# Norm pieces, choice and positions at later units, 39 tile places, and tile 0 multiplied inside the last body, in a one-layer language model tower

## The chip, the cores and the metric

The kernel runs on one core of one Trainium2 chip. The metric is device time of one execution in microseconds, the median of three runs. A trace is one profiled execution; its times count from the span's start.

## The reference, cut to what matters

Eight sequences of 512 tokens pass an embedding, one attention layer of 16 heads and one layer of eight experts, each token going to one expert.

```python
h = tok_embedding(x)                                   # 8 x 512 x 256, float32
h = h + attn(layernorm(h))                             # rope, causal softmax, W_o
n = layernorm(h)
chosen = argmax(n @ gate_w.T, axis=-1)                 # one of 8 experts a token
h = h + n + einsum('bsh,efh->bsef', n, expert_w)[chosen]
```

## The kernel before, in words

Every engine (`pe` is TensorE, `dve` VectorE, `act` ScalarE, `pool` GpSimd, `sp` SyncE) runs a program written out by hand: `start`, then `body(s, first, last)` for each of the eight sequences, then `end`. Engines meet only at semaphores, and the order inside a body is a list of conditions on the step `t`.

A body has 44 steps: four groups `g` of four heads, 11 units `k` each, `t = 11 g + k`. At a step TensorE multiplies one unit of pass 2 (`pass2_unit`, transposed scores of this sequence, L1151) and one unit of pass 1 (`pass1_unit`, scores for the row maxima, L1133 with the causal mask at L1131 and L1136), which runs 18 units (`LEAD`) ahead and so crosses into the next sequence. ScalarE takes the exponential of the pass 2 unit (`exp_unit`, L567) into one of eight places of `probs`, GpSimd masks its diagonal (`mask_unit`, L441), and VectorE takes the maximum of the pass 1 unit (`maximum`, L726). Pass 1 has three PSUM banks, so its unit of step `t` waits for the maximum of step `t - 3`.

The products with V (`pv`, L1170) of a group come by key block: block 1 at k = 6, block 2 at k = 10, blocks 3 and 4 at k = 2 and 3 of the next group. At k = 3 ScalarE copies the group's output (`out_T`), VectorE splits the maxima of the group that pass 1 has ended into three bfloat16 parts (`split_max`, L736 to L742); TensorE turns the parts (`turn_max`, L1106), ScalarE copies them (`max_row`), and SyncE writes them into the stacked queries for pass 2. The output is turned back (`turn_out`, L1113) and divided by the row sums (`divide`, L749 and L755).

Between these steps stands the rest of the layer for three sequences: for `n` (two ahead) the front norm in eleven pieces (`front_norm`, pieces 0 to 10; 0 to 3 statistics, 4 the aggregates L675, 5 to 9 an inverse root in small dependent instructions L678 to L690, 10 four scalings L697); for `f` (one ahead) projections (`project_qk`, `tokens_by`, L1076 and L1084), rope and the stacked parts; for `b` (one behind) output projection and residual (`residual`), the back norm in the same eleven pieces (`back_norm`), the choice of the expert (`choose`, L816 to L828), ranks of the tokens within their expert (`ranks`, TensorE, L1201), their places in the expert's list (`positions`, VectorE, L834 to L850) and the scatter of the rows to these places (`route`, GpSimd, L458). M0 and M1 are two PSUM banks that these small products share in turn. In the first body GpSimd also adds the identity to the expert weights (`add_identity`, L449).

Tokens of one expert fill tiles of 128 rows. The first `NA` tiles hold rows of the first seven sequences; VectorE computes where they are in the last body (`first_tiles`, L956 to L994, step 26). After the last body (`end`) each tile is loaded (SyncE, ring of `RT` = 10 places), turned (`turn_tile`, L1399), copied (`tile_T`), multiplied (`expert_tile`, L1412), added (`tile_sum`, L1023) and scattered to the output (`scatter`, GpSimd, L503). In between the last sequence gets its last heads, logits, norm, choice and positions, and four routes stand behind the seventh scatter (`ROUTED_AFTER` = 7); the tiles from `NA` on need them. A tile's load waits until the scatter ten tiles before has landed.

## Time and profile before

| what | value |
|---|---|
| time, median of three (lowest, highest) | 604.76 us (601.42, 606.49) |
| profiled execution, own time | 604.47 us |
| its span | 602.7 us |
| mean granted TensorE clock | 0.957 of full |
| busy: TensorE, VectorE, GpSimd, ScalarE | 511.1, 429.8, 327.8, 282.8 us |

The own time of the profiled execution is 1.8 us more than its span. Busy times are sums over the whole span; what holds a stage is read from the waits in it. A granted clock of 1.00 is the upper of TensorE's two levels (2.4 GHz), 0.50 the lower (1.2 GHz).

### The profile page before, as it was taken

To read this page: it belongs to the slowest core of one execution; us is meant where nothing else is said; L and a number is where in the kernel's file an instruction comes from. 1 tells how busy PE (TensorE), PEld (TensorE's weight loads), DVE (VectorE), ACT (ScalarE), POOL (GpSimd) and SP (SyncE) were. 2 spreads that over 40 slices of the span, in tenths; PEclk is the share of its full clock that TensorE was granted. 3 is DMA by queue.
4 is the path that set the end of the run, shared out by engine and by line. 5 is a ranking of instruction groups with operands and counts; after the bars stand their busy time and mean duration, and the time that the engine had idled before them with its cause. 6 is when DMAs were issued, how large, how long until landed. Compare 5 with 4: busy or idle time off the path is not lost.

```text
span 602.7 us, 11654 instructions
## 1 busy us (share of the span) xinstructions
PE 511.1 (85%) x3516; PEld 277.0 (46%) x3516; DVE 429.8 (71%) x1208; ACT 282.8 (47%) x537; POOL 327.8 (54%) x534
## 2 busy tenths in 40 slices
PE   0646979799989998999899999999999896896992
PEld 0322445345544554455445544554455452474761
DVE  3487776768886897689878977898778879274221
ACT  0030465447454755475557545755565554622220
POOL 4600388438745864486558555825672524437772
PEclk9976999899999998999999989999999997998897
DMA  5024432203230323032313331223132347547880
GB/s 136 16 83 130 161 81 79 62 1 82 79 112 33 83 79 107 29 82 78 106 40 80 83 99 35 80 73 114 28 85 73 103 71 143 162 140 233 283 275 4
DMA packets 48171, 57.59 MB, mean 96 GB/s; under 512 B 8801, under 2 KB 38912, under 8 KB 47976
## 3 DMA queue, kind: packets, MB, share of 16 engines
q1 hardware_dynamic: 40510, 41.36, 25.8%
q0 software_dynamic: 6016, 14.05, 6.4%
q10 hardware_dynamic: 1584, 1.44, 0.8%
q8 instruction: 29, 0.48, 0.3%
q14 instruction: 32, 0.26, 0.1%
HBM read 19.04 MB, written 16.07 MB: 58 GB/s over the span
## 4 chain that ended last, share of the span: by engine, by line
PE 45%; DVE 25%; issue 11%; ACT 6%; DMA 5%; POOL 5%; SPq 2%; POOLq 0%; ACTq 0%; DVEq 0%
PE ps L1076 10%; DVE negm L726 9%; PE ps L1170 8%; PE ps L1151 7%; PE ps L1133 6%; PE ps L1084 4%; ACT probs L567 4%; POOL qk L427 2%; PE ps L1412 2%; DVE xr L697 2%; PE ps L1136 2%; PE ps L1067 2%; PE ps L1113 2%; DMA out<-ks 2%; DVE qk L719 1%
## 5 line engine op out<-in xcount | busy, mean ns | idle before, releaser
L726 DVE TENSOR_REDUCE negm<-ps 128x1 f32<-128x384 f32 (+3 forms) x352 | 218.6, 636 | 77.3 <-PE ps L1136 71.4
L567 ACT ACTIVATE probs<-ps 128x512 f32<-128x512 f32 (+1 forms) x352 | 189.5, 559 | 135.8 <-PE ps L1151 112.2
L441 POOL TENSOR_SCALAR_AFFINE_SELECT probs<-probs 128x128 f32<-128x128 f32 (+2 forms) x352 | 119.1, 350 | 187.1 <-ACT probs L567 182.9
L1151 PE MATMUL ps<-qs,ks 99*128 99x256 bf16 (+3 forms) x512 | 130.0, 306 | 10.2 <-ACT probs L567 10.1
L1133 PE MATMUL ps<-ks,qs 96*128 96x384 bf16 (+3 forms) x512 | 134.9, 309 | 3.1 <-DVE negm L726 2.5
L1170 PE MATMUL ps<-probs,vbuf 128*32 128x512 f32 (+3 forms) x1024 | 99.2, 461 | 1.5 <-POOL probs L441 1.3
L1136 PE MATMUL ps<-causal,idb 128*128 128x128 bf16 x384 | 83.1, 224 | 0.0
L1151 PEld LDWEIGHTS ps<-qs,ks 99*128 99x128 bf16 x512 | 46.4, 99 | 74.8 <-issue 31.5
L1076 PE MATMUL ps<-xnT,wqk 128*128 128x512 f32 x128 | 71.0, 645 | 3.0 <-DVE qk L719 2.3
L1133 PEld LDWEIGHTS ps<-ks,qs 96*128 96x128 bf16 x512 | 48.0, 99 | 45.2 <-DVE negm L726 18.8
L521 ACT ACTIVATE xnT<-ps 128x256 f32<-128x256 f32 (+1 forms) x56 | 24.6, 444 | 76.0 <-PE ps L1399 48.6
L1412 PE MATMUL ps<-we,xnT 128*128 x160 | 46.0, 413 | 4.9 <-ACT xnT L521 3.4
L458 POOL DMA_INDIRECT routed_rows<-xr,pos x32 | 32.0, 1000 | 26.8 <-ACT probs L567 17.1
L521 ACT ACTIVATE parts<-qk 128x1024 bf16<-128x1024 f32 x32 | 33.8, 1057 | 26.4 <-DVE qk L867 13.5
L1136 PEld LDWEIGHTS ps<-causal,idb 128*128 128x128 bf16 x384 | 38.7, 101 | 14.5 <-issue 1.2
L414 POOL DMA_INDIRECT emb<-in_weight,ids x32 | 32.9, 1029 | 11.2 <-issue 9.5
L1084 PE MATMUL ps<-wv,xnT 128*128 128x272 f32 x128 | 36.4, 407 | 3.1 <-DVE attn L755 2.6
L1170 PEld LDWEIGHTS ps<-probs,vbuf 128*32 128x32 f32 x1024 | 20.4, 109 | 36.2 <-issue 19.1
L421 POOL TENSOR_TENSOR qk<-qk,turn 128x512 f32<-128x512 f32 x28 | 35.6, 1271 | 0.0
L1412 PEld LDWEIGHTS ps<-we,xnT 128*128 128x128 f32 x160 | 28.2, 196 | 13.1 <-issue 9.6
L432 POOL TENSOR_TENSOR parts<-qk,parts 128x1024 bf16<-128x1024 f32 x14 | 29.9, 2132 | 7.0 <-DVE mparts L742 7.0
L1084 PE MATMUL ps<-wo,bT 128*128 128x264 f32 x112 | 31.1, 400 | 0.7 <-DVE xr L773 0.7
(112 smaller groups left out, 582.5 us busy)
## 6 DMA issues: line engine op xcount, KB each, us to landing
qs<-parts SPq DMA_DIRECT2D x186, 64.0 KB
ks<-parts SPq DMA_DIRECT2D x176, 64.0 KB
qs<-routed_rows SPq DMA_DIRECT2D x20, 258.0 KB, 3.4
ks<-routed_rows SPq DMA_DIRECT2D x20, 258.0 KB, 3.5
routed_rows<-pad SPq DMA_DIRECT2D x9, 258.0 KB, 6.6
we<-in_w_exp SPq DMA_DIRECT2D x1, 2048.0 KB, 9.0
ks<-parts ACTq DMA_DIRECT2D x16, 64.0 KB
wqk<-in_w_qk SPq DMA_DIRECT2D x1, 512.0 KB, 3.9
```

What stands on the lines that cost most here:

```text
L421: nc.gpsimd.tensor_tensor(qk[:, t, eo, :], qk[:, t, eo, :], turn[:, t, eo, :], ALU.add if eo else ALU.subtract).then_inc(roped.sem, 1)
L441: nc.gpsimd.affine_select(out=v, in_=v, compare_op=ALU.is_ge, fill=zero, base=0, pattern=[[0, U2[k][2]], [1, P]], channel_multiplier=-1).t ...
L521: nc.scalar.activation(dst, src, ACT.Copy).then_inc(done.sem, 1)
L567: nc.scalar.activation(probs[:, n % RING, 0:w], ps[:, S2B + n % 2, 0:w], ACT.Exp, scale=HEAD_DIM ** -0.5).then_inc(exped.sem, 1)
L726: nc.vector.tensor_reduce(negm[:, g % 2, h0:h0 + n, i], ps[:, S1B + at % 3, 0:n * (i + 1) * P].rearrange("p (h w) -> p h w", h=n), AX.X, A ...
L1076: mm = pe.matmul(ps[:, bank, :], wqk[:, c, n, :], xnT[:, c, :], start=(c == 0), stop=(c == C - 1))
L1084: mm = pe.matmul(ps[:, bank + tile % 2, 0:w.shape[2]], src[:, c, tile * P:(tile + 1) * P], w[:, c, :], start=(c == 0), stop=(c == C - 1))
L1133: mm = pe.matmul(ps[:, bank, x_ * w:(x_ + 1) * w], q[0:TROWS, hd, i * P:(i + 1) * P], kk[0:TROWS, hd, 0:w], start=i > 0, stop=i == 0 and x ...
L1136: mm = pe.matmul(ps[:, bank, (x_ + 1) * w - P:(x_ + 1) * w], idb[:, :], causal[:, :], start=False, stop=True)
L1151: mm = pe.matmul(ps[:, S2B + at % 2, x_ * w:(x_ + 1) * w], ks[s.parity][:, hd, j * P:(j + 1) * P], qs[s.parity][:, hd, j * P:S], start=Tru ...
L1170: mm = pe.matmul(ps[32 * hh:32 * hh + 32, PVB, j * P:S], vaug[s.parity][:, j, g * GROUP + hh, :], pr[:, x_, :], start=(j == 0), stop=(j == ...
L1412: mm = pe.matmul(ps[:, YB[n % 3], 0:D], xinT[:, n % 2, c, :], we[:, c, bass.ds(e, 1), :].rearrange("p a d -> p (a d)"), start=(c == 0), st ...
```

## The change

Eight things move. (1) At k = 2 and 3 the products with V stand behind pass 1's unit, not ahead of it. (2) In a middle body the front norm's pieces 4 to 10 go from steps 23, 25, 29, 33 and 34 to 24, 27, 30, 35 and 37; the back norm's pieces 2 to 10 go from 24 to 31 to 25 to 34; ranks go from 34 to 36, positions from 36 to 38, routes from 37, 39, 41, 43 to 40 to 43. (3) `turn_max` at step 38 uses bank M1 and no longer waits for positions; `turn_out` at step 40 waits for the copied row, and `turn_xn` at 42 for the positions. (4) In the last body the back norm's pieces 5 to 10 and the positions go from steps 18 to 22 to step 26, ahead of `first_tiles`; routes go from 23, 25, 27, 29 to 28 to 31. (5) There is one tile place fewer, 39, and NA is 21 instead of 20. (6) Tiles 0 and 1 are turned at steps 41 and 42 of the last body and tile 0 is multiplied at 43. (7) In `end` every tile step is one tile further on beside the same other work, so seven sums stand ahead of the last positions. (8) Tile NA is multiplied before tile NA + 1 is turned.

```diff
-    NT = B * S // P + E
-    NA = ((B - 1) * S // P - (E - 1)) // 4 * 4
+    NT = B * S // P + E - 1
+    NA = (B - 1) * S // P - (E - 1)
...
-                        if t in ((23, 25, 27, 29) if last else (37, 39, 41, 43)):
-                            route(b, (t - (23 if last else 37)) // 2)
+                        if t in ((28, 29, 30, 31) if last else (40, 41, 42, 43)):
+                            route(b, t - (28 if last else 40))
...
                         if t == 38:
-                            max_row(f, 0, M0)
+                            max_row(f, 0, M1)
...
+                    if t in (42, 43) and last:
+                        tile_T(t - 42)
...
-                        for piece in {16: (0,), 17: (1,), 18: (2, 3), 23: (4, 5), 25: (6, 7), 29: (8,),
-                                      33: (9,), 34: (10,)}.get(t, ()):
+                        for piece in {16: (0,), 17: (1,), 18: (2, 3), 24: (4, 5), 27: (6, 7), 30: (8,),
+                                      35: (9,), 37: (10,)}.get(t, ()):
                             if n.c < B:
                                 front_norm(n, piece)
...
                         for piece in (
-                                {14: (0, 1), 17: (2, 3), 18: (4, 5), 19: (6, 7), 20: (8,), 21: (9,), 22: (10,)}
-                                if last else
-                                {21: (0,), 22: (1,), 24: (2, 3), 26: (4, 5), 27: (6, 7), 28: (8,), 30: (9,),
-                                 31: (10,)}).get(t, ()):
+                                {14: (0, 1), 18: (2, 3), 20: (4,)} if last else
+                                {21: (0,), 22: (1,), 25: (2, 3), 26: (4, 5), 28: (6, 7), 31: (8,), 33: (9,),
+                                 34: (10,)}).get(t, ()):
                             back_norm(b, piece)
-                        if t == (22 if last else 36):
+                        if t == 38 and not last:
                             positions(s, M0)
...
                     if t == 26 and last:
+                        positions(s, M0)
+                        for piece in range(5, 11):
+                            back_norm(b, piece)
                         first_tiles()
...
+                tile_sum(0)
                 divide(s, G - 1, misc(5))
-                tile_sums(0, 2)
+                tile_sums(1, 3)
...
-                        tile_sum({5: 3, 7: 4, 8: 5}[piece])
+                        tile_sum({5: 4, 7: 5, 8: 6}[piece])
                 positions(e, PVB)
                 back_norm(s, 10)
-                tile_sums(6, ROUTED_AFTER + 1)
+                tile_sums(7, ROUTED_AFTER + 1)
...
                     pass2_unit(s, g, k)
+                    if not last or t + LEAD < A1:
+                        pass1_unit(*ahead(s, t))
                     if k in (2, 3) and not (first and g == 0):
                         pv(s if g else b, (g - 1) % G, k)
-                    if not last or t + LEAD < A1:
-                        pass1_unit(*ahead(s, t))
...
-                    if t == 34 and not first and not last:
+                    if t == 36 and not first and not last:
                         pe.wait_ge(v_rdy.sem, v_rdy.at(f, 2))
                         ranks(s, M0)
                     if t == 38 and not last:
-                        if first:
-                            pe.wait_ge(v_rdy.sem, v_rdy.at(f, 2))
-                        else:
-                            pe.wait_ge(r_step.sem, r_step.at(b, 3))
-                        turn_max(f, 0, M0)
+                        pe.wait_ge(v_rdy.sem, v_rdy.at(f, 2))
+                        turn_max(f, 0, M1)
                     if t == 40:
                         if not last:
-                            pe.wait_ge(v_rdy.sem, v_rdy.at(f, 2))
+                            pe.wait_ge(mt_rdy.sem, mt_rdy.at(f, 1))
...
                     if t == 42 and n.c < B:
-                        pe.wait_ge(mt_rdy.sem, mt_rdy.at(f, 1))
+                        if not first:
+                            pe.wait_ge(r_step.sem, r_step.at(b, 3))
                         turn_xn(n, 0)
...
+                    if t in (41, 42) and last:
+                        turn_tile(t - 41)
+                    if t == 43 and last:
+                        pe.wait_ge(ta_step.sem, N_TA)
+                        pe.wait_ge(we_rdy.sem, C)
+                        expert_tile(0)
...
-                turn_tile(0)
                 pv(s, G - 1, 2)
+                turn_tile(2)
                 pv(s, G - 1, 3)
-                turn_tile(1)
...
-                expert_tile(0)
-                turn_tile(2)
+                expert_tile(1)
+                turn_tile(3)
...
                 turn_tile(NA)
-                expert_tiles(NA, NT)
+                expert_tile(NA)
+                turn_tile(NA + 1)
+                expert_tiles(NA + 1, NT)
```

## Rows read from the trace of the kernel before

**Rows 1.** By stage: length, busy PE, PEld, DVE, ACT, POOL, PEclk, DMA share, GB/s.

```profile
59.90:120.80 60.90, 53.87 (x372) 27.00 (x371) 44.60 (x103) 32.55 (x60) 37.18 (x60) 0.94 0.31 95
...
179.57:239.84 60.27, 56.29 (x408) 29.13 (x406) 48.85 (x140) 33.15 (x62) 37.47 (x64) 0.97 0.26 74
239.84:298.59 58.75, 54.80 (x409) 28.68 (x406) 48.63 (x140) 33.16 (x62) 36.88 (x62) 1.00 0.26 76
...
523.96:602.70 78.74, 58.82 (x301) 43.74 (x300) 29.27 (x99) 16.20 (x42) 43.15 (x45) 0.91 0.60 189
```

**Rows 2.** TensorE's timeline in body 3: start, length, what, [idle before].

```profile
283.17 1.18 PE L1084 MATMUL ps<-wv,xnT 128*128 128x272 f32 x4 [0.55 <-DVE attn L755]
...
287.40 0.49 PE L1201 MATMUL ps<-onehot,before 128*128 128x8 bf16 x14 [0.72 <-DVE onehot L828]
...
292.67 0.24 PE L1106 MATMUL ps<-idb,mparts 128*48 128x128 bf16 x1 [1.30 <-DVE cnt L842]
```

**Rows 3.** VectorE's timeline in body 3, steps 24 to 39.

```profile
274.19 0.69 DVE L726 TENSOR_REDUCE negm<-ps 128x1 f32<-128x512 f32 x1
...
278.33 0.36 DVE L675 BATCH_NORM_AGGREGATE mv<-stats 128x2 f32<-128x6 f32 x4
...
288.83 1.38 DVE L697 TENSOR_SCALAR xn<-emb,mv,rs 128x256 f32<-128x256 f32 x4
290.12 1.28 DVE L726 TENSOR_REDUCE negm<-ps 128x1 f32<-128x512 f32 x2
...
292.16 0.17 DVE L834 CAST xr<-tok 128x16 int32<-128x16 f32 x1
...
293.12 2.48 DVE L726 TENSOR_REDUCE negm<-ps 128x4 f32<-128x512 f32 x4
```

**Rows 4.** Busy time and granted clock (PEclk) of a short stretch of body 2.

```profile
233.20:236.50 3.30, 3.30 (x16) 1.14 (x15) 1.95 (x4) 0.84 (x2) 2.30 (x4) 0.50 0.30 104
```

**Rows 5.** Timelines of GpSimd, VectorE and TensorE in the first body.

```profile
102.88 2.37 POOL L449 TENSOR_TENSOR we<-we,idf 128x1024 f32<-128x1024 f32 x1
...
105.92 2.34 POOL L449 TENSOR_TENSOR we<-we,idf 128x1024 f32<-128x1024 f32 x1
...
106.51 2.40 DVE L685 TENSOR_TENSOR nv<-nv 128x4 f32<-128x4 f32 x1
...
113.50 0.22 PE L1106 MATMUL ps<-idb,mparts 128*48 128x128 bf16 x1 [1.01 <-DVE mparts L742]
```

**Rows 6.** Busy time in the last body, steps 17 to 32.

```profile
496.00:512.97 16.97, 11.93 (x93) 5.29 (x92) 15.64 (x66) 7.79 (x16) 7.66 (x16) 0.80 0.65 127
```

**Rows 7.** Timelines of VectorE and TensorE, last body and after it.

```profile
507.91 0.27 PE L1106 MATMUL ps<-idb,mparts 128*48 128x128 bf16 x1 [4.16 <-DVE mparts L742]
...
512.55 0.42 DVE L755 TENSOR_TENSOR attn<-ps,rden 128x256 f32<-128x256 f32 x1
...
514.28 0.60 PE L1067 MATMUL ps<-idf,attn 128*128 128x128 f32 x4
...
524.75 0.44 PE L1399 MATMUL ps<-idf,ks 128*128 128x128 f32 x2
...
526.71 1.13 PE L1412 MATMUL ps<-we,xnT 128*128 x4 [0.46 <-issue]
```

**Rows 8.** Timelines of VectorE and GpSimd, the end.

```profile
540.31 1.63 DVE L697 TENSOR_SCALAR xr<-xr,mv,nv 128x256 f32<-128x256 f32 x4
...
543.15 0.97 POOL L503 DMA_INDIRECT out<-qs  x1 [2.29 <-DVE ks L1023]
544.43 0.97 POOL L458 DMA_INDIRECT routed_rows<-xr,pos  x1 [0.30 <-issue]
...
549.54 0.97 POOL L503 DMA_INDIRECT out<-ks  x1 [0.30 <-issue]
...
570.82 0.97 POOL L503 DMA_INDIRECT out<-ks  x1 [1.12 <-DVE ks L1023]
...
592.97 0.97 POOL L503 DMA_INDIRECT out<-ks  x1 [0.30 <-issue]
```

More of the change, by code:

```diff
@@ L88, in tower @@
     W = 2 * D + 4
-    NT = B * S // P + E
-    NA = ((B - 1) * S // P - (E - 1)) // 4 * 4
+    NT = B * S // P + E - 1
+    NA = (B - 1) * S // P - (E - 1)
     RT = 10
-    assert NA % RT == 0 and NT % RT == 0 and B % 2 == 0 and S == 512
+    assert RT < NA and B % 2 == 0 and S == 512
     U1, U2 = [], []
@@ L389, in end @@
                 for u in range(RT):
-                    sp.wait_ge(y_out[u].sem, NT // RT * 16)
+                    sp.wait_ge(y_out[u].sem, len(range(u, NT, RT)) * 16)
             schedule(sp, start, body, end)
@@ L640, in end @@
                 e = s.plus(1)
-                tile_T(0)
+                tile_T(2)
                 out_T(s, G - 1)
-                tile_T(1)
-                tile_T(2)
+                tile_T(3)
                 attn_T(e, 1)
-                for n in range(3, NT):
+                for n in range(4, NT):
                     tile_T(n)
@@ L1043, in end @@
                 choose(e)
-                tile_sum(2)
+                tile_sum(3)
                 for piece in range(4, 10):
@@ L1267, in body @@
                     if t == 5 and last:
-                        pe.wait_ge(mt_rdy.sem, mt_rdy.at(s, 1))
+                        pe.wait_ge(r_step.sem, r_step.at(b, 0))
                         turn_out(b, G - 1, misc(4))
@@ L1425, in end @@
                 e = s.plus(1)
-                pe.wait_ge(ta_step.sem, N_TA)
-                pe.wait_ge(we_rdy.sem, C)
-                turn_tile(0)
                 pv(s, G - 1, 2)
+                turn_tile(2)
                 pv(s, G - 1, 3)
-                turn_tile(1)
                 pe.wait_ge(at_rdy.sem, at_rdy.at(s, 3))
                 turn_out(s, G - 1, misc(5))
-                expert_tile(0)
-                turn_tile(2)
+                expert_tile(1)
+                turn_tile(3)
                 pe.wait_ge(at_rdy.sem, at_rdy.at(s, G))
                 turn_rows(attn, misc(7), 1, aT_ps)
-                expert_tile(1)
+                expert_tile(2)
                 pe.wait_ge(aT_rdy.sem, aT_rdy.at(s, C))
@@ L1442, in end @@
                 last_logits()
-                expert_tile(2)
-                turn_tile(3)
-                expert_tiles(3, 5)
+                expert_tile(3)
+                turn_tile(4)
+                expert_tiles(4, 6)
                 ranks(e, PVB)
-                expert_tiles(5, NA)
+                expert_tiles(6, NA)
                 pe.wait_ge(tb_step.sem, N_TB)
                 turn_tile(NA)
-                expert_tiles(NA, NT)
+                expert_tile(NA)
+                turn_tile(NA + 1)
+                expert_tiles(NA + 1, NT)
             schedule(pe, start, body, end)
@@ L1489 @@
     cap = P + B * S
-    nt = B * S // P + E
+    nt = B * S // P + E - 1
     before = np.stack([np.triu(np.ones((P, P)), 1), np.ones((P, P))], axis=1).astype(ml_dtypes.bfloat16)
```

## The prediction

> **What bounds the kernel now.** I read the time by stages first [rows 1]: the first body takes 60.9 us, bodies 1 to 5 take 58.77, 60.27, 58.75, 60.31 and 58.50, with TensorE busy for about 55, and those at granted clock 0.97 (2 and 4) are 1.5 us longer than those at 1.00. So a body is TensorE's own work plus some 4 us in which it waits. Then TensorE's line of time in body 3, counted from 0 [rows 2]: its long waits are all for VectorE and all lie in steps 31 to 38. At 283.17 V's second half waits 0.55 us for a division, at 287.40 the ranks wait 0.72 us for the choice of experts, at 292.67 the turned maxima wait 1.30 us for the positions. Then VectorE's line in the same steps [rows 3]: from the maximum at 274.19 to the one at 293.12 not one row carries an idle mark. VectorE is full there, so what counts is which of its instructions stand ahead of the one that TensorE waits for. In the last body the same wait is 4.16 us at 507.91 [rows 7]. After 524 us GpSimd's scatters set the end: 32 intervals from 549.54 to 592.97, 1.357 us each, hardly above the 1.28 us at which routes and scatters follow each other without a wait [rows 8].
>
> The sum is made against the profiled execution: span 602.7 us, own time 604.47, so 1.8 us lie around the span; its time is 0.3 us under the median of three, 604.76.
>
> **Bodies 1 to 5, VectorE's order.** The same instructions run in another order. I follow the last maximum of the group (step 36) and its split, which turn_max at step 38 now waits for alone. In the old order the split ended with the positions' start, at 292.16 plus 0.08 of drain, 292.24. What changes ahead of it from 274.19 on: (a) the maximum of step 24 starts 0.3 us sooner, since pass 1 now stands before the PV of that step (some 0.6 us) and the two pieces f4, f5 no longer stand before the residual, which itself waits for TensorE; (b) f4, f5 come in: four aggregates of 0.36 us together and one small instruction, 0.48 us; (c) f10, the last step of the front norm, goes behind: 1.29 us from 288.83 to 290.12; (d) twice VectorE now waits some 0.05 us for TensorE. Together 292.24 - 0.3 + 0.5 - 1.3 + 0.1 = 291.2. The waits at steps 31 and 34 vanish (two three-instruction pieces fewer stand ahead of the division, and the ranks come four steps after the choice instead of two), but that only brings TensorE to step 38 sooner, at about 289.8, where it stands for 1.4 us until 291.2. Gain there 292.67 - 291.2 = 1.47 us.
>
> Some of it is given back. After the split VectorE has, ahead of the maximum of step 39: the maximum of 37 (0.60, two from 290.12 take 1.28 with 0.08 drain), f10 (1.29), the maximum of 38 (0.60), the positions (0.96, 292.16 to 293.12), and its own 0.60 with 0.08 drain: 291.1 + 4.1 = 295.2. Pass 1 of step 42 needs that maximum, because three banks go round; TensorE would be there 3.28 us after turn_max (292.67 to 295.95 in the old run, no wait between), at 294.5. A new wait of 0.75 us. Net gain 0.72 per body. The new waits written at step 42 for the positions and at step 40 for the turned row end before TensorE reaches them, by the same count.
>
> **PV behind pass 1.** TensorE's total is the same; the maximum starts 0.4 to 0.6 us sooner at every k = 2 and 3, the PV ends 0.45 us later. Who waits for the PV: ACT's out_T (it comes after its exponential, which covers it) and, at a sequence's start only, the exponentials of steps 1 and 3, whose ring place is freed by these very PVs (44 units over 8 places). With the projections between the steps this costs 0.06 us in bodies 1 to 6; in the last body, which has none, about 0.5 us, which takes up the 0.4 us that body 6 wins at its own step 38. So 5 x (0.72 - 0.06) = **3.3 us** for bodies 1 to 5 and 0 for body 6 with the entry of body 7; bounds for each body 0 (the new wait grows to the gain) and 1.47 (no new wait), so 0 to 7 us.
>
> **Routes at steps 40 to 43** stand on GpSimd between masks, at about 1 us each. The PV of next steps 2 and 3 needs the masks of steps 42 and 43; I find them done 2 us ahead. SyncE waits for the routes at the body's end and has its next row of maxima some 10 us later. Cost 0.
>
> **Body 0.** f9 sits at step 33, where its first instruction took 2.40 us beside GpSimd's add of the identity [rows 5]; two maxima and the split came late, and turn_max ran at 113.50. Now f9 stands behind the maximum of step 35 and f10 behind the split. With f9's first instruction still held until 108.9 (the end it had), the maximum of 36 starts at 109.3, split 1.5 us, turn_max at 110.9: gain **2.6 us**. The stretch of half clock behind it (113.7 on; 7.3 us from turn_max to the next body against 5.9 us in body 3) I take as gone with the wait: **1.4 us**, bounds 0 and 1.4.
>
> f8 moves from before the first identity add to about 102.4 to 102.95, against its start at 102.88 [rows 5]. The Trainium skill (SBUF — State Buffer, "Who interferes with whom") says that a VectorE instruction with two SBUF inputs waits for a GpSimd instruction that reads SBUF until that one is over. The 2.40 us row agrees. By that rule f8's last instruction could be held to 105.9, which would cost TensorE at most 0.6 us at step 34, and the sum would end 0.6 us higher.
>
> **Half clock in the bodies.** At 233.2 to 236.5 the granted clock is 0.5, the lower of the two levels (1.2 GHz), right after the waits of steps 34 and 38 [rows 4]; it costs 1.5 us, in bodies 2 and 4 but not in 1, 3 and 5, which have the same waits. The new wait at step 38 is as long. I take one such body instead of two: gain **1.5 us**, bounds a gain of 3.1 and a loss of 4.6 (all five).
>
> **Last body.** Steps 18 to 25 lose norm pieces and positions, so the split that ended before 507.91 can end at about 503. But now positions, six norm steps and first_tiles stand together before the division of step 29, and TensorE needs that division at step 33. VectorE's work up to it is the same in both orders, and in the old one it was full from 496 on, 15.64 us busy of 16.97 with only the gaps between dependent instructions [rows 6]; so the division ends not at 512.97 [rows 7] but, with 0.6 us won by pass 1 at steps 13, 14 and 0.3 us of new waiting, at 512.6. Step 33's turn_rows ran at 514.28, now 512.7: gain **1.6 us** of the 4.16. GpSimd's route at step 28 waits until the norm is done at about 507 and holds masks 29 to 32; the PV of step 32 so waits to 508.8, which is inside the same wait. TensorE then stands for some 5 us before 512.7 instead of 4.2 us before 507.9. The old stretch of half clock lay beside VectorE's work; the new one would lie over steps 33 to 36: loss **1.5 us**, bounds 0 and 3.
>
> **End.** Turns of tiles 0 and 1 and the product of tile 0 (0.44, 0.44 and 1.13 us, [rows 7]) now stand before the last PVs; part of it fills waits on ACT, and I put the last PV, and with it the last heads, the logits and the norm behind them, **0.9 us** later (0 to 2). Against that: tile sums 0 to 6 all come before the last norm step, so the seventh scatter, which ran at 543.15 after a wait of 2.29 us for a sum behind that step, runs before 540.5, and the first route starts 0.9 us (the delay of the seventh scatter behind its sum) after the norm's first row, some 0.7 us into the 1.63 us from 540.31, at 541.9 instead of 544.43: **2.5 us** [rows 8]. One tile fewer is one interval, **1.36 us**; bounds 0 (another chain sets the end) and 2.
>
> Sum: -3.3 - 2.6 - 1.4 - 1.5 - 1.6 + 1.5 + 0.9 - 2.5 - 1.4 = -11.9. 604.47 - 11.9 = 592.6; against the median I say **592.8 us**.
>
> **Rivals.** (1) The end doesn't move: the tile's loop (scatter, landing, load, turn, product, sum) takes as long as GpSimd's ten places, since late scatters wait up to 1.12 us for sums (570.82); then 1.36 and 2.5 are lost: 596.7. For it: such waits stand in the trace from 570 on. Against it: until 563 GpSimd works without a break. 0.14. (2) Half clock in all seven bodies: 1.5 us each, 592.8 + 6 x 1.5 = 601.8. For it: the wait at step 38 stays and ranks, 14 tiny products, move next to it. Against it: three of five bodies with that wait stayed at 1.00. 0.14. (3) The order does nothing in bodies 1 to 5, because VectorE is full and the wait only moves from step 38 to 42: 592.8 + 3.3 = 596.1. 0.11. (4) No half clock outside start and end: 592.8 - 1.5 - 1.5 = 589.8. 0.10. (5) Slower: both waits of a body (1.4 and 0.75) bring TensorE to half clock for twice as long, 6.8 us as at 506, 3.1 us each; from five such bodies on all gains are gone, with six it is 592.8 - 1.5 + 18.6 = 610. Nothing in the steady bodies shows it so far: 0.03. My own forecast, within 588 to 597, has 0.48.
>
> **Chances.** A run of this kernel tells about 1% (6 us) from no change, so faster means under 598.7: cases 1, 3, 4 and mine, less what spills over, 0.79; within, 0.18, mostly case 2; slower 0.03. The range 587 to 601 reaches from case 4 and its errors to nearly case 2.
>
> **What will show it.** Right, if turn_max at step 38 still waits, now for the split alone, and a new wait of under 1 us stands at step 42; if body 0 loses its 1 us waits at steps 36 to 38; if the last body's long wait has moved from step 27 to step 33; if the first route comes before 543 less the earlier gains. Wrong, if the steady bodies gain nothing, if granted clocks of 0.97 stand in most of them, or if the 32 scatters behind the routes take longer than 1.36 us each.

## The result: 1% faster, half of the forecast gain

After the change the kernel takes 599.66 us (median of 20 runs, 594.86 to 604.22), before it 605.27 (20 runs, 601.42 to 609.37): ratio 0.990, 95% interval 0.9875 to 0.9924, so 6 us faster. The forecast was 592.8 us. The ratios here and below are taken without a kernel's slow runs and are not the quotients of the medians, from which they differ by up to 0.0024. The times of the changed kernel follow the granted clock: the runs at 0.963 to 0.965 took 594.9 to 596.3 us, those at 0.938 to 0.942 took 602.0 to 604.2. Its profiled execution took 598.28 us (span 596.5, clock 0.952).

By stages, in the order of the columns of [rows 1] (length, busy TensorE, weight loads, VectorE, ScalarE, GpSimd, granted clock, DMA share, GB/s): body 0, bodies 3, 5 and 6, the last body up to the start of step 43, and what is left. A body is cut at the first product of its step 0.

```profile
60.36:119.10 58.74, 52.08 (x363) 25.90 (x361) 46.46 (x100) 32.55 (x60) 37.41 (x60) 0.94 0.31 95
235.73:293.71 57.98, 54.72 (x408) 28.79 (x406) 48.81 (x140) 33.52 (x62) 37.42 (x63) 1.00 0.27 77
351.73:411.75 60.02, 57.30 (x408) 29.91 (x406) 49.22 (x140) 33.63 (x62) 33.23 (x58) 0.94 0.25 73
411.75:469.41 57.66, 55.40 (x400) 28.55 (x397) 44.83 (x117) 33.03 (x61) 31.03 (x55) 0.97 0.26 75
469.41:519.91 50.50, 42.73 (x323) 21.50 (x319) 34.11 (x106) 26.74 (x53) 21.37 (x50) 0.90 0.50 115
519.91:596.50 76.59, 57.90 (x304) 42.60 (x304) 28.91 (x98) 16.68 (x43) 43.49 (x46) 0.91 0.60 190
```

Cut in the same way (body 0 from 61.35 and the end from 522.48, where [rows 1] has 59.90 and 523.96), the kernel before took 59.45 in body 0, 58.77, 60.27, 58.75, 60.32, 58.48 in bodies 1 to 5, 56.54 in body 6, 48.55 in the last and 80.26 behind it. A middle body at full clock is now 57.98 us, 0.5 to 0.8 less. Body 0 has won 0.7 instead of the 4.0 forecast. Body 6 and the last body have lost 1.1 and 1.95. The end has won 3.7. The granted clock is 0.50 for 6.8 us of body 5 and for 3.4 us each of body 6 and body 1 (58.66 us). The stretch ahead of body 0, which the change leaves alone, took 60.36 us instead of 61.35; it lies between 59.1 and 62.2 in the kept traces, so this 1.0 us is no more than it varies by.

Timelines of the changed kernel (start, length, engine, line, what, [idle before, releaser]): body 0, body 3, last body, end.

```profile
100.97 2.92 DVE L686 TENSOR_TENSOR nv<-nv 128x4 f32<-128x4 f32 x1
103.93 3.56 DVE L688 SCALAR_TENSOR_TENSOR nv<-nv 128x4 f32<-128x4 f32 x1
...
101.23 0.30 POOL L441 TENSOR_SCALAR_AFFINE_SELECT probs<-probs 128x128 f32<-128x128 f32 x1
101.50 2.37 POOL L449 TENSOR_TENSOR we<-we,idf 128x1024 f32<-128x1024 f32 x1
103.82 0.76 POOL L441 TENSOR_SCALAR_AFFINE_SELECT probs<-probs 128x256 f32<-128x256 f32 x2
104.55 2.33 POOL L449 TENSOR_TENSOR we<-we,idf 128x1024 f32<-128x1024 f32 x1
...
108.26 0.39 PE L1137 MATMUL ps<-ks,qs 96*128 96x512 bf16 x1 [3.57 <-DVE negm L727]
...
285.27 0.28 PE L1137 MATMUL ps<-ks,qs 96*128 96x256 bf16 x1 [0.43 <-DVE negm L727]
...
287.26 0.22 PE L1110 MATMUL ps<-idb,mparts 128*48 128x128 bf16 x1 [1.48 <-DVE mparts L743]
...
291.22 0.34 PE L1137 MATMUL ps<-ks,qs 96*128 96x384 bf16 x1 [0.55 <-DVE negm L727]
...
498.94 0.22 PE L1110 MATMUL ps<-idb,mparts 128*48 128x128 bf16 x1 [0.92 <-DVE mparts L743]
...
504.50 1.24 PE L1174 MATMUL ps<-probs,vbuf 128*32 128x384 f32 x8 [2.06 <-POOL probs L441]
...
508.69 0.42 DVE L756 TENSOR_TENSOR attn<-ps,rden 128x256 f32<-128x256 f32 x1
...
509.17 1.12 PE L1071 MATMUL ps<-idf,attn 128*128 128x128 f32 x4 [2.89 <-DVE attn L756]
...
538.46 0.97 POOL L503 DMA_INDIRECT out<-qs  x1 [0.30 <-issue]
540.42 0.97 POOL L458 DMA_INDIRECT routed_rows<-xr,pos  x1 [0.99 <-DVE xr L698]
```

In body 0 of the kernel before, two more waits stood ahead of the one at 113.50 [rows 5]:

```profile
108.91 0.42 PE L1170 MATMUL ps<-probs,vbuf 128*32 128x128 f32 x8 [1.07 <-POOL probs L441]
...
111.98 0.28 PE L1133 MATMUL ps<-ks,qs 96*128 96x256 bf16 x1 [1.18 <-DVE negm L726]
```

Read against [rows 2]: the waits of steps 31 and 34 are gone, step 38 waits 1.48 us for the split alone, and a new wait of 0.55 stands at step 42, all as forecast; one of 0.43 for a maximum, just ahead of step 38's, was not in the forecast. Against [rows 5]: the three waits of 1.0 to 1.2 us at steps 36 to 38 are gone, and one of 3.57 us stands at step 34 in their place, because two instructions of f8 (piece 8 of the front norm, L686 and L688), on 128x4 numbers, took 2.92 and 3.56 us beside GpSimd's two adds and the masks between them. Against [rows 7]: the wait at step 27 fell from 4.16 to 0.92 us, and behind it stand 2.06 at step 32, for the mask behind the first route, and 2.89 at step 33, for the division. Against [rows 8]: the seventh scatter runs at 538.46 and the first route at 540.42, which is 20.5 us behind the start of step 43 instead of 22.0 (544.43 less 522.48).

### The profile page after: what moved, and what is told of

Read it like the earlier page. It is cut to its first block, busy times and chain, and to the rows that moved or that the text cites. A ratio compares the mean times of both kernels' runs of the same rounds, so it can differ in the third digit from the quotient of the medians.

```text
span 596.5 us, 11622 instructions
## 1 busy us (share of the span) xinstructions
PE 511.0 (86%) x3510; PEld 277.6 (47%) x3510; DVE 435.0 (73%) x1207; ACT 285.1 (48%) x536; POOL 328.8 (55%) x533
## 4 chain that ended last, share of the span: by engine, by line
PE 52%; DVE 26%; issue 9%; ACT 4%; DMA 3%; POOL 2%; SPq 2%; POOLq 0%; ACTq 0%; DVEq 0%
PE ps L1080 11%; DVE negm L727 9%; PE ps L1174 8%; PE ps L1155 8%; PE ps L1137 7%; PE ps L1088 6%; PE ps L1420 3%; ACT probs L567 3%; PE ps L1140 2%; PE ps L1071 2%; PE ps L1117 2%; DVE xr L698 2%; DVE nv L688 2%; SPq L297 2%; DVE qk L720 2%
## 5 line engine op out<-in xcount | busy, mean ns | idle before, releaser
L441 POOL TENSOR_SCALAR_AFFINE_SELECT probs<-probs 128x128 f32<-128x128 f32 (+2 forms) x352 | 121.0, 352 | 199.5 <-ACT probs L567 191.2
L1420 PE MATMUL ps<-we,xnT 128*128 x156 | 44.8, 411 | 4.7 <-ACT xnT L521 2.3
L1174 PEld LDWEIGHTS ps<-probs,vbuf 128*32 128x32 f32 x1024 | 20.5, 109 | 32.8 <-issue 21.0
L432 POOL TENSOR_TENSOR parts<-qk,parts 128x1024 bf16<-128x1024 f32 x14 | 29.9, 2133 | 4.0 <-DVE mparts L743 4.0
```

The costliest lines, as they stand in the source:

```text
L441: nc.gpsimd.affine_select(out=v, in_=v, compare_op=ALU.is_ge, fill=zero, base=0, pattern=[[0, U2[k][2]], [1, P]], channel_multiplier=-1).t ...
L1174: mm = pe.matmul(ps[32 * hh:32 * hh + 32, PVB, j * P:S], vaug[s.parity][:, j, g * GROUP + hh, :], pr[:, x_, :], start=(j == 0), stop=(j == ...
L1420: mm = pe.matmul(ps[:, YB[n % 3], 0:D], xinT[:, n % 2, c, :], we[:, c, bass.ds(e, 1), :].rearrange("p a d -> p (a d)"), start=(c == 0), st ...
```

## The experiments

Twelve kernels, each compared with the kernel before on the same chip; there its median was 605.59 us beside e1 to e4, 605.43 beside e5 to e8 and 603.70 beside e9 to e12. PV stands for the products with V. The first four are edits of the changed kernel, the next four each make one part of the change alone, the last four follow from these.

| run | median us | ratio to before | 95% interval |
|---|---|---|---|
| the change | 599.66 | 0.990 | 0.9875–0.9924 |
| e1: f8 at step 28 in body 0 | 596.96 | 0.9863 | 0.9827–0.9898 |
| e2: division ahead of first_tiles | 597.29 | 0.9876 | 0.9839–0.9912 |
| e3: e1 and e2 | 594.35 | 0.9792 | 0.9743–0.9841 |
| e4: wait of step 38 filled | 598.14 | 0.9875 | 0.9834–0.9916 |
| e5: PV behind pass 1 alone | 599.13 | 0.9908 | 0.9876–0.994 |
| e6: spread pieces alone | 603.34 | 0.9951 | 0.9912–0.9989 |
| e7: last body's order alone | 608.41 | 1.0058 | 1.0032–1.0084 |
| e8: end alone | 605.44 | 0.9976 | 0.9937–1.0015 |
| e9: e1, e2 and e4 | 591.29 | 0.9775 | 0.9737–0.9813 |
| e10: e1, e4, old last body | 591.39 | 0.9775 | 0.9735–0.9815 |
| e11: e9, routes later | 594.36 | 0.9816 | 0.9776–0.9856 |
| e12: the change, PV ahead again | 603.10 | 0.9966 | 0.993–1.0003 |

**e1: f8 away from the identity.**

```diff
-                        for piece in {16: (0,), 17: (1,), 18: (2, 3), 24: (4, 5), 27: (6, 7), 30: (8,),
+                        for piece in {16: (0,), 17: (1,), 18: (2, 3), 24: (4, 5), 27: (6, 7), (28 if first else 30): (8,),
```

> The changed kernel with piece 8 of the front norm at step 28 in the first body alone (step 30 in the others, as changed). Theory: in the first body this piece's first two instructions are held beside GpSimd's two adds of the identity (2.92 and 3.56 us in the changed kernel's trace), and that is the 3.57 us for which TensorE waits at step 34. At step 28 they run ahead of the first add: the wait at step 34 goes, the first body is 2.5 to 3.5 us shorter than in the changed kernel, the whole 2 to 3.5 us. Rival: the first body is held by the PV of step 35 or 36, whose mask stands behind the second add, and by half clock; then the wait moves there and the whole changes by less than 1 us.

Bodies 0 and 1 by the windows of this run, and rows of body 0's timeline:

```profile
59.57:115.93 56.36, 52.01 (x361) 26.18 (x360) 41.37 (x99) 32.19 (x60) 37.29 (x60) 0.95 0.31 96
115.93:174.75 58.82, 56.11 (x408) 29.42 (x406) 48.99 (x140) 33.50 (x62) 34.41 (x59) 0.97 0.23 62
```

```profile
106.90 1.20 DVE L686 TENSOR_TENSOR nv<-nv 128x4 f32<-128x4 f32 x1
...
110.19 0.22 PE L1110 MATMUL ps<-idb,mparts 128*48 128x128 bf16 x1 [0.46 <-DVE mparts L743]
```

Body 0 is 56.36 us, 2.4 less than with f8 at step 30; f9's first instruction is held for 1.20 us only. The medians agree (2.7 us less), though the two intervals overlap. Bodies 1 to 5 did not keep their 57.98: the second row is one of five at 58.7 to 60.0, with half clock in each. Body 6, at full clock here, took 56.05.

**e2: the division ahead of first_tiles.** first_tiles moves from step 26 to step 29, behind the division.

```diff
                         for piece in range(5, 11):
                             back_norm(b, piece)
-                        first_tiles()
...
+                    if t == 29 and last:
+                        first_tiles()
```

> The changed kernel with first_tiles of the last body behind the division of step 29 instead of ahead of it. Theory: the division at 508.39 stands behind 5.2 us of first_tiles and sets step 33 (turn_rows at 509.17). With it ahead, step 33 follows the PV of step 32, which waits for a mask behind the first route (504.5): turn_rows 2.5 to 3 us sooner, the stretch of half clock behind it shorter, the whole 3 to 5 us less. Rival: the end hangs on the tile loads and the routes, and first_tiles ends later here, so the gain is lost again before the last scatter: less than 1 us.

```profile
502.11 0.43 DVE L756 TENSOR_TENSOR attn<-ps,rden 128x256 f32<-128x256 f32 x1
...
503.25 1.50 PE L1175 MATMUL ps<-probs,vbuf 128*32 128x384 f32 x8 [2.13 <-POOL probs L441]
...
505.09 1.06 PE L1072 MATMUL ps<-idf,attn 128*128 128x128 f32 x4
```

The row of step 33 carries no idle mark any more, and the last body takes 47.15 us instead of 50.50 (half clock 6.8 us instead of 10.2). The median fell by 2.4 us, with overlapping intervals; the wait for the mask at step 32 stays. In this profile bodies 1 to 5 were at full clock from end to end, though the edit doesn't touch them and their waits of 1.48 us at step 38 are there:

```profile
120.66:410.60 289.94, 273.63 (x2032) 144.08 (x2030) 244.04 (x700) 167.47 (x310) 178.14 (x301) 1.00 0.26 74
```

**e3: both together.**

> Both edits together. Theory: they act in different bodies and add up: 5 to 8 us under the changed kernel, near 592 to 594 us, which is where the forecast stood. Rival: the granted clock takes back what waits are removed (another stretch at half clock elsewhere): less than the larger of the two alone.

594.35 us; its interval lies below that of the change. So the two losses are separate, and with both mended the forecast is nearly met. The half clock in the middle bodies is what I took to be left; e9 tests it.

**e4: the wait at step 38 filled.** Two extra products, whose result is overwritten, run on TensorE while it would stand.

```diff
                         pe.wait_ge(v_rdy.sem, v_rdy.at(f, 2))
+                        for _ in range(2):
+                            pe.matmul(ps[:, M1, :], wqk[:, 0, 0, :], xnT[:, 0, :], start=True, stop=True)
                         turn_max(f, 0, M1)
```

> The changed kernel with two more products of 128x512 float32 on TensorE at step 38 of bodies 0 to 6, ahead of the wait for the split maxima, into the bank that turn_max then overwrites. They take some 0.9 us, less than the wait of 1.48 us that stands there. Theory: the stretches at granted clock 0.5 in the bodies follow this wait, so with it filled there are none in steps 39 to 43 of bodies 1 to 6 and the whole is 1.5 to 4 us shorter than the changed kernel (two or three stretches of 1.5 us). Rival: the clock falls for other reasons; the same count of stretches, the same time within 1 us.

Body 0, bodies 1 to 5 in one window, and body 6:

```profile
60.70:121.18 60.48, 53.84 (x366) 26.51 (x364) 46.64 (x100) 32.46 (x60) 37.38 (x60) 0.94 0.30 92
121.18:411.18 290.00, 282.24 (x2052) 147.48 (x2050) 244.12 (x700) 167.49 (x310) 178.57 (x301) 1.00 0.26 74
411.18:467.94 56.76, 55.51 (x404) 28.61 (x402) 44.63 (x117) 33.00 (x61) 31.34 (x56) 1.00 0.25 72
```

Bodies 1 to 5 all take 57.99 to 58.03 us and body 6 56.76, none with a stretch at half clock; the mean clock is 0.970 instead of 0.952. One such profile proves little, since e2's has none in bodies 1 to 5 without the products. But the profiles of e9, e10 and e11, which have the products too, show none in bodies 1 to 6 either, and five of e4's six runs have a mean clock of 0.963 to 0.971 and the sixth 0.960, where the changed kernel's twenty lie at 0.938 to 0.965. So the half clock of the middle bodies hangs on TensorE's stand at step 38, though not every such stand brings it.

The products took 1.93 us, not the 0.9 expected:

```profile
113.56 1.93 PE L1379 MATMUL ps<-xnT,wqk 128*128 128x512 f32 x4
```

In bodies 1 to 5 they cost nothing (57.98 without them at full clock), since the wait at step 42 shrank with them, from 0.55 to 0.32 us in body 3. In body 6 they cost 0.7 us (56.76 against e1's 56.05). In body 0 no wait stands at step 38 of the changed kernel, and turn_max came 1.7 us later: 60.48 instead of 58.74. That is why only about 1.5 us of gain is left in the time, within the intervals.

**e5: PV behind pass 1 alone,** in the kernel before.

```diff
-                    if k in (2, 3) and not (first and g == 0):
-                        pv(s if g else b, (g - 1) % G, k)
                     if not last or t + LEAD < A1:
                         pass1_unit(*ahead(s, t))
+                    if k in (2, 3) and not (first and g == 0):
+                        pv(s if g else b, (g - 1) % G, k)
```

> The kernel before with one part of the change: PV of key blocks 3 and 4 stands behind pass 1 of its step. My theory (only the order on TensorE changes, its sum stays, and bodies still end by VectorE's row of work at step 38): within 1 us of the kernel before, bodies 1 to 5 shorter by at most 0.4 us each, since the maximum of a step starts 0.4 to 0.6 us sooner, and the entry of the last body 0.5 us longer. Rival: this order alone gives the gain of the steady bodies (VectorE is full there and gets its work sooner), then bodies 1 to 5 are 0.7 us shorter each and the kernel is 3 us faster.

My theory fell: this one part is 5.6 us faster, as much as the whole change. The rival named the right place, the steady bodies. Body 3 in windows:

```profile
237.84:296.08 58.24, 54.92 (x408) 28.88 (x406) 48.46 (x140) 33.32 (x62) 36.88 (x62) 1.00 0.26 76
```

Timelines of that body from GpSimd's subtraction of step 14 (L432) on, first of the kernel before, then of e5:

```profile
262.23 2.13 POOL L432 TENSOR_TENSOR parts<-qk,parts 128x1024 bf16<-128x1024 f32 x1 [0.96 <-DVE mparts L742]
...
264.84 2.13 POOL L427 TENSOR_TENSOR qk<-qk,parts 128x1024 f32<-128x1024 f32 x1
...
267.00 1.06 ACT L521 ACTIVATE parts<-qk 128x1024 bf16<-128x1024 f32 x1 [1.74 <-POOL qk L427]
...
268.59 0.40 PE L1151 MATMUL ps<-qs,ks 99*128 99x128 bf16 x4 [0.43 <-ACT probs L567]
```

```profile
259.89 2.13 POOL L432 TENSOR_TENSOR parts<-qk,parts 128x1024 bf16<-128x1024 f32 x1 [0.53 <-DVE mparts L742]
...
262.48 2.14 POOL L427 TENSOR_TENSOR qk<-qk,parts 128x1024 f32<-128x1024 f32 x1
...
264.66 1.06 ACT L521 ACTIVATE parts<-qk 128x1024 bf16<-128x1024 f32 x1 [1.29 <-POOL qk L427]
...
266.25 0.40 PE L1151 MATMUL ps<-qs,ks 99*128 99x128 bf16 x4
...
280.57 1.19 PE L1084 MATMUL ps<-wv,xnT 128*128 128x272 f32 x4 [0.26 <-DVE attn L755]
```

The bodies begin at 239.84 and 237.84. GpSimd's program waits at step 14 for the split of the maxima, and the split came sooner: the wait is 0.53 instead of 0.96 us. So GpSimd's next subtraction (L427) starts 24.64 us into the body instead of 25.00, and ScalarE's copy of its result, 1.06 us, which goes ahead of the exponentials, is sooner by the same 0.34 (27.16 and 26.82). So the exponential that step 21 waits for is there, and TensorE's wait of 0.43 us is gone; at step 31 the wait for the division is 0.26 instead of 0.55 [rows 2]. That is 0.5 us a body, which runs through to its end. All seven bodies are shorter: 58.87, 58.26, 59.88, 58.24, 58.52, 57.69, 55.89 us, with half clock in one of bodies 1 to 5 instead of two. Bodies 1, 3 and 5, at full clock in both, won 0.51, 0.51 and 0.79 us by this part, and 0.79, 0.78 and 0.49 by the whole change (57.98, 57.97 and 57.99 in e2's profile).

Not all of the 5.6 us is this mechanism. The six runs of e5 have a mean clock of 0.961, the 29 of the kernel before beside them 0.956, and among those 29 a line through the times falls by 3.9 us for each 0.01 of clock (608.1 us at 0.948, 601.8 at 0.966). So by my estimate some 1.9 us go with the clock and about 4 us with the sooner exponentials. Whether the edit itself raised the clock is not shown.

**e6: the spread pieces alone** (parts 2 and 3 of the change in the kernel before: both norms, ranks, positions and the routes of the middle bodies).

> The kernel before with the pieces of both norms, the ranks, the positions and the routes of the steady bodies at their new steps, and nothing else. My theory: bodies 1 to 5 are 0.4 to 0.8 us shorter each (the wait for the choice at the ranks goes, the one at step 38 stays at 1.4 us), body 0 gains under 1 us because f8 stands beside GpSimd's add of the identity, the last body and the end stay: 2 to 4 us faster. Rival: without the other order of PV and pass 1 these bodies gain nothing, 0 to 1 us.

Bodies 3 and 5:

```profile
241.17:301.58 60.41, 57.25 (x409) 29.73 (x406) 49.09 (x140) 33.37 (x62) 38.17 (x64) 0.94 0.26 74
...
361.05:419.34 58.29, 54.61 (x408) 28.56 (x406) 48.65 (x140) 33.26 (x62) 32.36 (x57) 1.00 0.26 76
```

0.9951: 3 us, inside my theory's 2 to 4, but not by its path. In the one body at full clock it is worth 0.2 us (58.48 before), where the theory had 0.4 to 0.8. At step 35 TensorE is 1.9 us ahead, but the waits of steps 38 (0.43 and 1.48) and 42 (0.54) take it back. In this profile bodies 1 to 4 have half clock behind step 38 and body 0 is 2 us longer (61.41); its own time, 605.80 us, is none better than before, so where the 3 us of the ratio lie isn't shown.

**e7: the last body's order alone.**

```diff
-                                {14: (0, 1), 17: (2, 3), 18: (4, 5), 19: (6, 7), 20: (8,), 21: (9,), 22: (10,)}
+                                {14: (0, 1), 18: (2, 3), 20: (4,)}
...
-                        if t == (22 if last else 36):
+                        if t == 36 and not last:
                             positions(s, M0)
...
                     if t == 26 and last:
+                        positions(s, M0)
+                        for piece in range(5, 11):
+                            back_norm(b, piece)
                         first_tiles()
...
-                        if t in ((23, 25, 27, 29) if last else (37, 39, 41, 43)):
-                            route(b, (t - (23 if last else 37)) // 2)
+                        if t in ((28, 29, 30, 31) if last else (37, 39, 41, 43)):
+                            route(b, t - 28 if last else (t - 37) // 2)
```

> The kernel before with the new order of the last body alone: norm pieces 5 to 10 and the positions at step 26, the routes at steps 28 to 31. My theory: the long wait at step 27 goes, one of 2 to 3 us for the division comes at step 33 with half clock behind it, and the last body takes 48.5 to 50.5 us from its start to step 43 (48.55 before, 50.50 after), so the kernel is 0 to 2 us slower. Rival: the last body loses nothing by its own order and was longer after the change only through the 0.75 us at its entry and the tiles turned in it: then it is at or under 48.5 us and the kernel at the time of before or up to 1.5 us faster.

```profile
507.15 1.51 PE L1173 MATMUL ps<-probs,vbuf 128*32 128x384 f32 x8 [2.05 <-POOL probs L441]
...
511.81 1.12 PE L1070 MATMUL ps<-idf,attn 128*128 128x128 f32 x4 [2.61 <-DVE attn L755]
```

```profile
471.35:522.34 50.99, 42.47 (x320) 20.86 (x316) 34.29 (x106) 26.42 (x53) 20.31 (x49) 0.90 0.49 109
506.90:517.10 10.20, 7.33 (x28) 2.83 (x28) 4.58 (x17) 2.17 (x4) 5.50 (x10) 0.50 0.42 137
```

By itself this order is a loss of 3.5 us (1.9 to 5.1), more than I expected. 2.4 us of it are seen in the body: the same two waits as in the changed kernel, and 10.2 us of half clock behind them (6.8 us before), make it 50.99 us instead of 48.55.

**e8: the new end alone** (39 places, tiles 0 and 1 turned and tile 0 multiplied in the last body, the sums one tile ahead).

> The kernel before with the new end alone: 39 tile places, tiles 0 and 1 turned and tile 0 multiplied in the last body, the sums one tile ahead. My theory: the stretch behind the last body is 3 to 3.6 us shorter (80.26 before, 76.58 after), 1.3 us of it for the tile that is gone and the rest for the first route that starts sooner, and the kernel is 2.5 to 3.6 us faster. Rival: the earlier routes need the earlier norm of the last body; then only the tile's 1.3 us shows, and turning tiles in the last body takes up part of it: 0.5 to 1.3 us.

```profile
476.14:526.08 49.94, 43.26 (x320) 21.67 (x320) 33.27 (x106) 26.53 (x53) 20.25 (x49) 0.90 0.49 107
526.08:604.10 78.02, 57.20 (x304) 41.39 (x304) 28.98 (x98) 16.63 (x43) 43.28 (x46) 0.96 0.60 188
```

The end is 2.2 us shorter here (78.02 against 80.26), and 1.45 of it is the first route, at 546.58, which is 20.50 us behind step 43 as in the changed kernel. So it doesn't need the earlier norm of the last body, which the rival made its condition. But the last body is 1.4 longer, at the same waits, with 10.2 us of half clock where the kernel before had 6.8. The time is 1.5 us lower by the ratio and not at all by the medians; the interval reaches from 3.8 us faster to 0.9 slower, so the size stays open.

**e9: the three repairs in one.**

> The changed kernel with f8 at step 28 of body 0, the division ahead of first_tiles in the last body, and two extra products in the wait of step 38, whose result is overwritten. My theory: the three repairs lie in different bodies and add, 599.7 - 3 - 2.5 - 2 = 592 us, between 590 and 594.5. Rival: the half clock that one of them removes comes back elsewhere (f8 alone and both together had it in more bodies), then the third adds nothing: 594 to 596.

591.29 us, where the kernel before took 603.70: they add, within the intervals, and the gain reaches the 11.9 us that were forecast, though by three repairs that the forecast did not have. Body 0 takes 56.33, bodies 1 to 5 57.99 to 58.02, body 6 56.75.

**e10: e9's repairs with the old last body** (norm pieces at steps 17 to 22, positions at 22, routes at 23, 25, 27 and 29).

> As the kernel with the three repairs, but with the old order of the last body (norm pieces at steps 17 to 22, positions at 22, routes at 23 to 29) in place of the division ahead of first_tiles. My theory: the new order of the last body is worth nothing by itself, its loss of 2.4 us in the body is the division's place; so with the old order the last body takes 48.8 to 49.5 us, 1.5 to 2.5 us more than with the division ahead (47.2), and the kernel 593.5 to 595. Rival: the old order is the better one whatever is done to the new one, 592 or less.

The body takes 48.95 us as my theory had it, but the kernel takes 591.39, as the rival had it. What I hadn't counted is in e9's last body (48.09 us, where e2's took 47.15): the tiles turned at steps 41 and 42 there wait for their rows.

```profile
510.22 0.44 PE L1410 MATMUL ps<-idf,qs 128*128 128x128 f32 x2 [0.86 <-DMA qs<-routed_rows]
...
512.27 0.44 PE L1410 MATMUL ps<-idf,ks 128*128 128x128 f32 x2 [1.39 <-DMA ks<-routed_rows]
```

In e10 the routes come sooner, no such wait stands there, and what follows is 1.7 us shorter (77.14 against 78.85; e9 has 3.4 us at half clock right behind these waits, from 512.8 on). So beside the other repairs the new order of the last body, even with the division ahead, brings nothing that these runs show.

**e11: e9 with the routes at steps 33 to 36** and the norm's last piece behind the division.

> As the kernel with the three repairs, and in the last body the routes stand at steps 33 to 36 instead of 28 to 31 and the norm's last piece behind the division of step 29. My theory: the wait of 2.1 us at step 32 for the mask behind route 0 goes, the division ends 1.3 us sooner, and the last body is 1.5 to 2 us shorter, up to 3.5 if the half clock behind that wait goes as well: 588.5 to 590.5. Rival: the wait only moves, to the division at step 33 or, since the routes come 5 us later, to the loads of the first tiles at the end: within 0.7 us of the kernel with the three repairs.

```profile
505.05 0.99 POOL L458 DMA_INDIRECT routed_rows<-xr,pos  x1 [0.18 <-ACT probs L567]
```

```profile
512.30 0.69 PE L1411 MATMUL ps<-idf,qs 128*128 128x128 f32 x2 [5.29 <-DMA qs<-routed_rows]
```

The rival had the path right: the wait at step 32 went, one of 0.67 us for a mask stands at step 39, and one of 5.29 us for tile 0's rows came at step 41, 6.3 us behind the end of the last route's instruction (505.05 plus 0.99). It had the size too small: the time is 594.36, 3.1 us above e9 by the medians, though the intervals overlap.

**e12: the changed kernel with PV ahead of pass 1 again.** e5's diff the other way round.

> The changed kernel with PV of key blocks 3 and 4 ahead of pass 1 again, the rest as changed. My theory, after this part alone gave 5.6 us: it carries nearly all of the gain, the rest adds up to nothing (about -3.0, +3.5 and -1.4 us), so the kernel is at 604 to 606, the time of before. Rival, the account of the prediction, in which this order was worth 0.2 us a body: 600.5 to 601.5.

0.9966, with an interval that just holds the time before and, at its other end, the rival's 601.5 (0.9938 of 605.27). So 4.0 of the 6.1 us go with this part (0.990 against 0.9966), give or take 2.7: most of the gain. The sum of e6, e7 and e8 (-3.0 + 3.5 - 1.5 = -1.0 us) agrees within its uncertainty, some 4 us. Here too the clock has a share: the ten fastest of e12's twelve runs have a mean clock of 0.953, the kernel before beside them 0.958.

## Why the forecast was half right

The direction was right, and the range held the time. The 6 us that are missing are three mis-sized terms: body 0, where a norm piece moved beside GpSimd's adds was priced at 0.6 us at most and cost a wait of 3.57; the half clock in the bodies, which fell less than forecast; and the last body, forecast at -0.1 and found at +1.95. Together they missed by 7.5 us in the profile, of which the end and the stretch ahead of body 0 gave back 1.7. The parts measured alone, -5.6, -3.0, +3.5 and -1.5 us, add up to -6.6; the whole is -6.1. Against the steps of the prediction:

- **Bodies 1 to 5.** Forecast 3.3 us, found 3.4 at full clock (57.99 against the mean of 58.77, 58.75 and 58.48, five times). The waits at steps 38 and 42 came as computed, 1.48 and 0.55 for 1.4 and 0.75. But the cause was put in the wrong place. I gave VectorE's new order nearly all of it and wrote of PV behind pass 1 that it "costs 0.06 us"; e5 shows that PV's place alone carries 0.5 to 0.8 us a body, and e6 that the order alone carries 0.2. That the term still came out right is luck. I had followed the sooner maximum only at step 24, for TensorE's next wait on VectorE. The maximum at steps 13 and 14 also releases, by its split, GpSimd's subtractions, ScalarE's copy and so an exponential. And "its long waits are all for VectorE" left out two waits on ScalarE of nearly the 0.55 us that I listed: 0.48 at 262.62 and 0.43 at 268.59, step 21.
- **Body 0.** "By that rule f8's last instruction could be held to 105.9, which would cost TensorE at most 0.6 us at step 34": it was held to 107.49, and TensorE waited 3.57 us there. So the 2.6 and 1.4 us of this body became 0.7; e1 gets 2.4 us back, which shows the cause. The Trainium skill (SBUF — State Buffer, "Who interferes with whom") names the right partner, a VectorE instruction with two SBUF inputs against a GpSimd one that reads SBUF. The trace agrees with the page on the pair. I took f8 as held by one add; two of its three instructions were held, one to 0.02 and one to 0.6 us behind the end of an add, and the second add began only after the second of them had started. So VectorE was held longer than by my reading of the rule, not until one GpSimd instruction is over but over several that follow without a gap, a mask (101.23, 103.82) and an add (101.50, 104.55) each time. The row of 2.40 us that I had called agreeing showed it: it ends at 108.91, 0.65 us behind the end of its add (105.92 plus 2.34).
- **Half clock in the bodies.** "I take one such body instead of two": in the profile of the change there are two such bodies among 1 to 5, of 58.66 and 60.02 us, and body 6 is a third (57.66 against 56.05 at full clock in e1's profile). The excess over a body at full clock was 3.2 us in bodies 1 to 5 before and is 2.7 now: a gain of 0.5 instead of 1.5, and body 6 lost 1.1 us that I had put at 0. e4 and e9 to e11 show that the cause was the right one, the stand at step 38. How many bodies it falls on is not fixed: with the same waits at step 38, two of bodies 1 to 5 in the profile of the change, five in e1's and none in e2's. I had no row that could have said it.
- **Last body.** The wait at step 27 did go and the one at step 33 did come. The terms for it were mis-sized. Step 33's turn_rows came 39.76 us into the body instead of 40.35, a gain of 0.6 where I had 1.6: the division ended 0.66 us later in the body than before, not sooner; first_tiles alone took 5.2 us (503.15 to 508.36) where it had taken 4.5 (507.68 to 512.22). And from step 33 to step 43 it is 10.74 us instead of 8.20, a loss of 2.5 where I had 1.5 for the half clock (10.2 us of it instead of 6.8); the turns of tiles 0 and 1 are in this stretch too. Forecast -0.1, found +1.95 in the profile; e7 puts this part alone at +3.5 us for the kernel. I had placed the waiting mask "inside the same wait", but the stand for it and for the division are two, with work between them.
- **End.** Forecast -3.0 us, found -3.7 in the profile. The mechanism is seen: the seventh scatter runs ahead of the norm's last step, and the first route 1.4 us sooner behind step 43, where the 2.5 and 0.9 us of the forecast make 1.6. In the time its worth by itself is not settled: e8 shows 2.2 us in the stage and 1.5, with no change inside the interval, in the time.

None of the rivals came as written. That of half clock in all bodies (601.8) was the nearest in kind.

## What to carry to other kernels

When work is moved on the engine in the middle, follow every engine that the sooner result releases, to the next wait on each, not only the wait that made you look: here the smallest edit, a swap of two lines, carried most of the gain. Measure the parts of a bundled change alone; three of these four about cancelled out. And before a step is moved, list what will stand beside it on the other engines at the new place: one norm piece beside GpSimd's adds cost 2.4 us, and first_tiles, queued on VectorE ahead of the division that TensorE waited for, made the last body 3.4 us longer (50.50 against 47.15). Work put into a wait is free only where the wait is: the two products of e4 cost nothing in bodies 1 to 5 and 1.7 us in body 0.

## What the runs showed of the hardware

- Two VectorE instructions on 128x4 float32, which take 0.16 us each in the last body, took 2.92 and 3.56 us beside GpSimd's adds over 128x1024. The first row starts at 100.97, 0.5 us before the add (101.50), and ends at 103.89, 0.02 behind it; a mask on GpSimd, from 101.23 to 101.53, stands between. GpSimd's adds kept their 2.37 and 2.33 us.
- TensorE fell to the lower of its two levels, granted clock 0.50, behind stands of 1.0 to 1.5 us in bodies in which it hardly stands otherwise. The same stand of 1.48 us was followed by it in some bodies and not in others of one execution, and in e2's profile in none of bodies 1 to 5. With two products put into the stand none of bodies 1 to 6 had it, in four profiles (e4, e9, e10, e11).
- A stretch at half clock has no fixed price: 3.4 us of it made a body 1.5 us longer in the kernel before (60.27 against 58.75) and 0.7 in the changed one (58.66 against 57.98), and 6.8 us made one 2.0 longer (60.02). That waits which would have come anyway took up a part of it is likely, but not shown.
